# The second graph aggregation in plain float32 instead of two fp16 parts

### Which function is being tuned?

```python
def gat_conv(x, edge_index, W, a_src, a_dst, bias, heads, out_ch, concat):
    ...
    xl = (x @ W).reshape(n, heads, out_ch)
    ...
    e = jax.nn.leaky_relu(alpha_src[src] + alpha_dst[dst], 0.2)
    m = jax.ops.segment_max(e, dst, num_segments=n)
    e = jnp.exp(e - m[dst])
    s = jax.ops.segment_sum(e, dst, num_segments=n)
    alpha = e / (s[dst] + 1e-16)
    msg = xl[src] * alpha[:, :, None]
    out = jax.ops.segment_sum(msg, dst, num_segments=n)
    ...
    return out + bias
...
h1 = h
h = gat_conv(h, edge_index, W2, a_src2, a_dst2, b2, 1, OUT_DIM, False)
h = layer_norm(h, g2, be2)
h = h + (h1 @ Wr2 + br2)
```

### Which lines change?

The rows are kept as one float32 tile `xl` instead of two fp16 parts, the bias is added where the projection evicts them, and the aggregation multiplies the float32 weights directly. The ring of weights grows from three to six, and the loop over the steps ends one turn earlier. The softmax weights of a target sum to one after the division, so a bias added to every row comes out as a bias of the result.

```diff
-def aggregate_pairs_phase(nc, name, c, cols, shift_dram, ctot_dram, xl_hi, xl_lo, xl_unscale, rows, bias, gain, shift_row, more):
+def aggregate_one_phase(nc, name, c, cols, shift_dram, ctot_dram, xl, rows, gain, shift_row, more):
...
-        NC, CW = NT // 2, 2 * P
+        NC, CW, RING = NT // 2, 2 * P, 6
...
-        weight = ph.sb("weight", [P, 3, CW])
-        p_hi, p_lo = ph.sb("p_hi", [P, 4, CW], F16), ph.sb("p_lo", [P, 4, CW], F16)
...
+        weight = ph.sb("weight", [P, RING, CW])
...
-                        sp.dma_start(bias_row[:, :], bias.partition_broadcast(P)).then_inc(bias_in, 16)
...
-                def first_part(n):
-                    act.wait_ge(weight_s, n + 1)
-                    if n >= 4:
-
-                        act.wait_ge(used, n - 3)
-                    act.activation(p_hi[:, n % 4, :], weight[:, n % 3, :], ACT.Copy).then_inc(hi_s, 1)
...
-                    v.scalar_tensor_tensor(out=weight[:, n % 3, :], in0=e[:, n % 2, :], scalar=1.0,
+                    if n >= RING:
+                        v.wait_ge(used, n - RING + 1)
+                    v.scalar_tensor_tensor(out=weight[:, n % RING, :], in0=e[:, n % 2, :], scalar=1.0,
                                            in1=counts[:, n % 4, :], op0=ALU.min, op1=ALU.mult).then_inc(weight_s, 1)
 
-                def second_part(n):
-                    v.wait_ge(hi_s, n + 1)
-                    v.tensor_tensor(p_lo[:, n % 4, :], weight[:, n % 3, :], p_hi[:, n % 4, :], ALU.subtract)\
-                        .then_inc(lo_s, 1)
...
-                    for b in range(2):
-                        small_n.done(v.tensor_scalar(inverse[:, u, b, :], total[:, u, :], xl_unscale[:, b:b + 1], None,
-                                                     ALU.mult))
-                    small_n.wait()
                     for k in range(2):
                         for b in range(2):
...
-                            v.scalar_tensor_tensor(out=y[:, u, k, here], in0=acc[:, u, k, b, 0:half],
-                                                   scalar=inverse[:, u, b, k:k + 1], in1=bias_row[:, here],
-                                                   op0=ALU.mult, op1=ALU.add).then_inc(out_s, 1)
+                            v.tensor_scalar(y[:, u, k, b * half:(b + 1) * half], acc[:, u, k, b, 0:half], total[:, u, k:k + 1], None,
+                                            ALU.mult).then_inc(out_s, 1)
...
-                    pe.wait_ge(lo_s, n + 1)
+                    pe.wait_ge(weight_s, n + 1)
...
                         for b, (at, w) in enumerate(cut):
-                            for pa, xb in ((p_hi, xl_hi), (p_hi, xl_lo), (p_lo, xl_hi)):
-                                last = pe.matmul(acc[:, i % 2, k, b, 0:w], pa[:, n % 4, k * P:(k + 1) * P],
-                                                 xb[:, s, at:at + w], start=s == 0 and pa is p_hi and xb is xl_hi,
-                                                 stop=s == NT - 1 and pa is p_lo)
+                            last = pe.matmul(acc[:, i % 2, k, b, 0:w], weight[:, n % RING, k * P:(k + 1) * P],
+                                             xl[:, s, at:at + w], start=s == 0, stop=s == NT - 1)
                     last.then_inc(used, 1)
...
-        jobs += [(by_block(g["W2"], j * half, j * half + half), half, "parts",
-                  lambda t, j=j: (half_row(xl_hi, t, j), half_row(xl_lo, t, j), 1, XL2_FACTOR, xl2_unscale[:, j:j + 1]))
-                 for j in range(2)]
+        jobs += [(by_block(g["W2"], j * half, j * half + half), half, "biased",
+                  lambda t, j=j: (half_row(xl, t, j), bias2[:, j * half:j * half + half], 1)) for j in range(2)]
         project_pair_phase(nc, "proj2", f_hi, f_lo, h_unscale, kb2, jobs, most,
                            beside=lambda ph: Maxima(ph, 1, ident, cols2, src_rows, no_edge_dram, shifts),
-                           ones=(xl_hi, xl_lo, [half]))
+                           ones=(xl, None, [half]), row_load=((bias2, g["b2"]),))
```

More of the change, by code:

```diff
@@ L2521, in aggregate_pairs_phase @@
         larger, e = ph.sb("larger", [P, 2, CW]), ph.sb("e", [P, 2, CW])
-        weight = ph.sb("weight", [P, 3, CW])
-        p_hi, p_lo = ph.sb("p_hi", [P, 4, CW], F16), ph.sb("p_lo", [P, 4, CW], F16)
-        total, inverse = ph.sb("total", [P, 2, 2]), ph.sb("inverse", [P, 2, 2, 2])
-        bias_row = ph.sb("bias", [P, c])
+        weight = ph.sb("weight", [P, RING, CW])
+        total = ph.sb("total", [P, 2, 2])
         vec = ph.sb("vec", [P, 3, c])
@@ L2529, in aggregate_pairs_phase @@
         acc = ph.ps("acc", [P, 2, 2, 2, 512])
-        more_s, e_made, larger_s, weight_s, hi_s, lo_s, used, small, out_s, bias_in, shift_in, vec_in, vec_made = (ph.sem(x) for x in (
-            "more", "e_made", "larger", "weight", "hi", "lo", "used", "small", "out", "bias_in", "shift_in", "vec_in", "vec_made"))
+        more_s, e_made, larger_s, weight_s, used, small, out_s, shift_in, vec_in, vec_made = (ph.sem(x) for x in (
+            "more", "e_made", "larger", "weight", "used", "small", "out", "shift_in", "vec_in", "vec_made"))
         counts_in = [ph.sem(f"counts_in{k}") for k in range(4)]
@@ L2565, in _ @@
                         .then_inc(e_made, 1)
-                    if n:
-                        first_part(n - 1)
                     if i and s == 9:
                         norm.deviation(act, 2 * (i - 1), 2)
-                first_part(len(steps) - 1)
                 norm.deviation(act, 2 * (NC - 1), 2)
@@ L2591, in weigh @@
                     v.wait_ge(counts_in[n % 4], (n // 4 + 1) * 16)
-                    v.scalar_tensor_tensor(out=weight[:, n % 3, :], in0=e[:, n % 2, :], scalar=1.0,
+                    if n >= RING:
+                        v.wait_ge(used, n - RING + 1)
+                    v.scalar_tensor_tensor(out=weight[:, n % RING, :], in0=e[:, n % 2, :], scalar=1.0,
                                            in1=counts[:, n % 4, :], op0=ALU.min, op1=ALU.mult).then_inc(weight_s, 1)
-                def second_part(n):
-                    v.wait_ge(hi_s, n + 1)
-                    v.tensor_tensor(p_lo[:, n % 4, :], weight[:, n % 3, :], p_hi[:, n % 4, :], ALU.subtract)\
-                        .then_inc(lo_s, 1)
                 small_n = Steps(v, small)
                 def finish(g):
-                    if g == 0:
-                        v.wait_ge(bias_in, 16)
                     if g >= 2:
@@ L2613, in finish @@
                     small_n.wait()
-                    for b in range(2):
-                        small_n.done(v.tensor_scalar(inverse[:, u, b, :], total[:, u, :], xl_unscale[:, b:b + 1], None,
-                                                     ALU.mult))
-                    small_n.wait()
                     for k in range(2):
                         for b in range(2):
-                            here = slice(b * half, (b + 1) * half)
-                            v.scalar_tensor_tensor(out=y[:, u, k, here], in0=acc[:, u, k, b, 0:half],
-                                                   scalar=inverse[:, u, b, k:k + 1], in1=bias_row[:, here],
-                                                   op0=ALU.mult, op1=ALU.add).then_inc(out_s, 1)
+                            v.tensor_scalar(y[:, u, k, b * half:(b + 1) * half], acc[:, u, k, b, 0:half], total[:, u, k:k + 1], None,
+                                            ALU.mult).then_inc(out_s, 1)
                 def tile_stats(g, k):
@@ L2650, in between @@
                             norm_step(i - 2, k, s - 2)
-                for n in range(len(steps) + 2):
+                for n in range(len(steps) + 1):
                     if n < len(steps):
                         find_larger(n)
-                    if n > 1:
-                        second_part(n - 2)
                     if 0 < n <= len(steps):
@@ L2707, in gat_layers @@
         cols, cols2 = right_of(ctx, "cols", [P, NT, 2 * heads]), right_of(ctx, "cols2", [P, NT, 2])
-        xl2_unscale = right_of(ctx, "xl2_unscale", [P, 2])
         wr_top = right_of(ctx, "wr_top", [P, 2])
@@ L2745, in gat_layers @@
         kept.close()
-        xl_hi, xl_lo = (right_of(right, f"xm{k}", [P, NT, D + 2], F16) for k in range(2))
+        xl, bias2 = right_of(right, "xm", [P, NT, D + 2]), right_of(right, "bias2", [P, D])
         def half_row(x, t, j):
@@ L2754, in gat_layers @@
                                  rows[:, t, j * half:j * half + half], 1)) for j in range(2)]
-        jobs += [(by_block(g["W2"], j * half, j * half + half), half, "parts",
-                  lambda t, j=j: (half_row(xl_hi, t, j), half_row(xl_lo, t, j), 1, XL2_FACTOR, xl2_unscale[:, j:j + 1]))
-                 for j in range(2)]
+        jobs += [(by_block(g["W2"], j * half, j * half + half), half, "biased",
+                  lambda t, j=j: (half_row(xl, t, j), bias2[:, j * half:j * half + half], 1)) for j in range(2)]
         project_pair_phase(nc, "proj2", f_hi, f_lo, h_unscale, kb2, jobs, most,
```

(5 more changed lines are left out.)

### Where does the old version spend its time?

The page is one execution under the profiler, slowest core; times in us unless marked ns, Lnnn a source line. Parts: engine busy times, 40 slices in busy tenths (PEclk is TensorE's granted clock), DMA queues, the critical chain, the costliest instruction groups (busy, mean ns, idle before and its releaser), DMA issues. The chain is left out here.

```text
span 4686.3 us, 69991 instructions
## 1 busy us (share of the span) xinstructions
PE 4115.3 (88%) x26985; PEld 2729.8 (58%) x26985; DVE 2326.4 (50%) x4559; ACT 1136.9 (24%) x2193; POOL 180.1 (4%) x222
## 2 busy tenths in 40 slices
PE   3995999999995899999999798699769859879997
PEld 1663555555553455555555687247535448767777
DVE  7985333333334433333333545468833743367774
ACT  5551111111111110111111222004401411137772
POOL 0000000000000000000000000000000000022220
PEclk9997999999997999999999899899989959989999
DMA  3762112111111111111110111212121214243322
GB/s 95 146 151 62 55 54 54 52 51 51 53 52 46 44 51 52 54 54 53 52 52 19 55 41 58 99 50 84 56 106 49 81 39 129 79 90 70 69 47 91
DMA packets 309962, 309.94 MB, mean 66 GB/s; under 512 B 175123, under 2 KB 266203, under 8 KB 309518
## 3 DMA queue, kind: packets, MB, share of 16 engines
q1 hardware_dynamic: 173934, 214.03, 16.2%
q10 hardware_dynamic: 125584, 41.09, 4.1%
q0 software_dynamic: 10128, 50.35, 3.1%
HBM read 237.08 MB, written 68.20 MB: 65 GB/s over the span
## 5 line engine op out<-in xcount | busy, mean ns | idle before, releaser
L1018 PE MATMUL rgcn_sums<-rgcn_counts,x_part 128*128 128x512 f16 (+1 forms) x5760 | 1022.3, 339 | 5.2 <-issue 5.2
L1018 PEld LDWEIGHTS rgcn_sums<-rgcn_counts,x_part 128*128 128x128 f16 x5760 | 560.9, 98 | 458.4 <-issue 7.5
L990 PE MATMUL rgcn_prod<-w_hi,rgcn_m_hi 128*128 128x384 f16 x2160 | 705.4, 327 | 18.2 <-DVE rows L1093 18.2
L990 PE MATMUL rgcn_prod<-w_lo,rgcn_m_hi 128*128 128x384 f16 x2160 | 705.4, 327 | 0.0
L990 PE MATMUL rgcn_prod<-w_hi,rgcn_m_lo 128*128 128x384 f16 x2160 | 705.2, 326 | 0.0
L1048 ACT ACTIVATE rgcn_m_hi<-rgcn_mean 128x512 f16<-128x512 f32 (+1 forms) x324 | 173.0, 551 | 1724.5 <-DVE rgcn_mean L1082 1631.6
L1093 DVE SCALAR_TENSOR_TENSOR rows<-rgcn_prod,rgcn_unscale,rows 128x384 f32<-128x384 f32 x360 | 221.8, 617 | 567.3 <-PE rgcn_prod L990 567.2
L1082 DVE TENSOR_TENSOR rgcn_mean<-rgcn_sums,rgcn_inv 128x512 f32<-128x512 f32 (+1 forms) x288 | 161.0, 587 | 670.2 <-PE rgcn_sums L1018 660.3
L990 PEld LDWEIGHTS rgcn_prod<-w_hi,rgcn_m_hi 128*128 128x128 f16 x2160 | 211.7, 98 | 160.1 <-DVE rows L1093 19.7
L990 PEld LDWEIGHTS rgcn_prod<-w_hi,rgcn_m_lo 128*128 128x128 f16 x2160 | 211.7, 98 | 140.3 <-issue 1.0
L990 PEld LDWEIGHTS rgcn_prod<-w_lo,rgcn_m_hi 128*128 128x128 f16 x2160 | 211.6, 98 | 140.3 <-issue 0.8
(11 more groups left out here) (418 smaller groups left out, 6748.9 us busy)
## 6 DMA issues: line engine op xcount, KB each, us to landing
rgcn_counts<-edge_counts SPq DMA_DIRECT2D x320, 128.0 KB, 2.1
w_raw<-L_gnn_W POOLq DMA_DIRECT2D x16, 2304.0 KB, 9.4
edge_counts<-adj_stage ACTq DMA_DIRECT2D x80, 320.0 KB, 4.0
proj_none<-no_edge SPq DMA_DIRECT2D x20, 640.0 KB, 4.1
experts_raw<-L_ffn_W SPq DMA_DIRECT2D x8, 1152.0 KB, 5.7
rgcn_counts<-edge_counts SPq DMA_DIRECT2D x160, 56.5 KB, 1.8
rgcn_inv<-inverse_degrees POOLq DMA_DIRECT2D x32, 256.0 KB, 3.4
attn_qk<-qk_hi SPq DMA_DIRECT2D x12, 640.0 KB, 3.0
```

Of the source, the lines that this page charges most:

```text
L990: last = pe.matmul(prod[h][:, 0:HD], a[k][:, f, at], b[w_k][:, f, half(h)], start=f == 0 and b is w_hi and a is m_hi, stop=f == KB - 1 and ...
L1018: last = pe.matmul(sums[f][:, 0:width(c)], part[:, s, f * P:(f + 1) * P], counts[:, s % CS, 0:width(c)], start=s == 0 and part is x_hi, st ...
```

### How long did it take before?

| | before |
|---|---|
| median of three runs | 4695.01 us |
| the profiled execution | 4687.97 us |
| its span in the trace | 4686.3 us |
| TensorE matmul busy | 4115.3 us (88%) |
| VectorE busy | 2326.4 us (50%) |
| ScalarE busy | 1136.9 us (24%) |
| matmuls of the second aggregation (L2683) | 600, first start 3643.9 us, last start 3755.1 us |

### Did it help?

The kernel needs nearly the same time, 0.28% more.

| | before | after |
|---|---|---|
| median of nine runs each | 4694.05 us | 4707.48 us (4704.3 to 4710.64) |
| ratio after / before, 95% interval | | 1.0028, 1.0018 to 1.0038 |
| the profiled execution | 4687.97 us | 4707.53 us |
| its span in the trace | 4686.3 us | 4705.9 us |
| the stage: first `larger` to the first VectorE instruction of the next stage | 3640.10 to 3771.28, 131.2 us | 3644.11 to 3791.56, 147.5 us |

The change makes the kernel 13.4 us slower by the medians; the interval of the ratio allows 8.4 to 17.8 us. The two profiled executions lie 19.6 us apart, of which 4.0 us had come about before the stage began: in the first aggregation, whose code is the same on both sides, the changed kernel is already 4.3 us later (its last `larger` starts at 3366.2 before, at 3370.5 after). So the stage is compared by its own length, which grew by 16.3 us.

What follows compares the result with a forecast made beforehand. The prediction took TensorE to bound the second aggregation at 130.6 us, 19 us more than before; 19 - 0.9 - 1.9 - 1 gave about 15 us slower, 4710 us, 8 times in 10 between 4703 and 4716.

Steps and rivals of the forecast that it cites:

- VectorE stops being the limit: Second aggregation: a ScalarE copy and a VectorE subtraction, 0.42 us each, leave every step, so VectorE no longer limits.
- the slow start: Start of the second aggregation's matmuls: 24 took 6.1 us where 3.9 would do at full clock, so 2.2 us more.
- A float32 matmul of 385 columns costs two instructions of 321 ns: Second aggregation on TensorE: 215 ns at 258 columns scaled to 321 ns; 400 such instructions take 128.4 us.
- The first matmul comes about 0.9 us earlier: Start of the second aggregation: the first matmul waits for two operations fewer, giving back about 0.9 us.
- The last rows are finished 1.9 us sooner after the last matmul: End of the second aggregation: with six weights in the ring, the last rows finish at once instead of 1.9 us later.
- Perhaps 1 us from small operations and the projection's end: Small operations at the end and the projection's shorter last eviction give back perhaps 1 us.
- The rival, float32 as cheap per product as three fp16 matmuls: Second aggregation: float32 matmuls of 385 columns cost about 483 ns, TensorE needs 98.8 us, kernel near 4682 us; faster 0.04.
- The rival's other number, VectorE at about 100 us beside TensorE: Second aggregation, in the same rival: VectorE needs about 100 us beside TensorE's 98.8 us; faster 0.04.

### Why was the prediction right, and where it was loose?

**The main cause.** The second aggregation (the stage: 50 steps, from its first operation on VectorE to the first one of the next stage) became slower because TensorE, not VectorE, sets its length after the change, and four plain float32 matmuls take more of TensorE than the twelve fp16 ones they replace: 2.59 us a step against 1.96 (twelve at 163 ns, their spacing in full stretches). What shows it is one run that changed only the multiplication: on the new order of the work, with each float32 matmul replaced by three fp16 ones (the low parts left out), the stage fell from 147.5 to 117.0 us and the kernel to 4672.24 us, 16.3 us ahead of the kernel before (4688.58 us in the same set of runs).

The two halves of the change by the length of the stage. The upper left is the whole kernel before, which also has a ring of three weights and a longer finish of the rows; on the lower left only the copy and the subtraction were put back:

| | with the copy and subtraction of the parts | without them |
|---|---|---|
| three fp16 products | 131.2 us (the kernel before) | 117.0 us |
| float32 | 147.5 us | 147.5 us (the kernel after) |

Taking the parts' work away, with the rest of the new order, is worth 14.2 us while TensorE multiplies fp16, 10.4 of them in TensorE's stretch; how much of that is the copy and the subtraction alone was not run. Once TensorE multiplies float32, the copy and the subtraction are worth nothing. The change lifted one limit, VectorE, and put a higher one, TensorE's float32 matmuls, in its place.

Point by point:

- *VectorE stops being the limit.* Right. After the slow start (the first matmuls, below the full clock) TensorE is busy for 20 of 20 us up to the end of its work, VectorE for 14.26 of 20 late in the stage where it had been at 19.39.
- *A float32 matmul of 385 columns costs two instructions of 321 ns, scaled from the first aggregation's 258 columns.* Right but for the size: 324 ns, from the 2.59 us between two weights, so 1 us more on the stage. The 3 ns come from the reading and not from the scaling. The 215 ns of the first aggregation were 20 us divided by 93 instructions, and such a count includes those that only reach into the window. The timeline gives the spacing:

```profile
3199.77 20.39 PE L2504 MATMUL agg_banks<-gat_xl,agg_weight 128*128 128x258 f32 x93
```

20.39 us less the 0.38 of the last one, in 92 gaps, is 217.5 ns, and scaled by 385/258 that is 324.6. In the same way the 161 ns read for fp16 are 163. With the slow start at 2.1 us (2.2 predicted), TensorE's stretch, from its first matmul to the end of its last, grew by 20.0 us, from 111.6 to 131.6, where 19 was forecast.

- *The first matmul comes about 0.9 us earlier.* Right: 3.8 us after the stage's first operation on VectorE before, 2.9 us after.
- *The last rows are finished 1.9 us sooner after the last matmul.* Right in size (1.9 us became 0.1). The reason given, six weights in the ring, was not needed: in one execution with a ring of three TensorE waited only for the first weight, the last-but-one rows still ended before the last matmul, and the stage took 147.1 us.
- *Perhaps 1 us from small operations and the projection's end.* Too small: 1.7 us. The finishing took 12.9 us instead of 13.9, up to the next stage, 0.6 of it a shorter pause between the stages; from the start of the projection's last matmul to the stage's first operation 14.2 instead of 14.9.

The sum of the terms as measured is 20.0 - 0.9 - 1.8 - 1.0 - 0.7 = 15.6 us, by the two traces, against 15 predicted; the two misses, 1.0 us too little for TensorE and 0.7 us too little given back, nearly cancel. The medians say 13.4, with an interval of 8.4 to 17.8 us that holds 15.6 too. In the later runs the two float32 variants that also had a stage of about 147 us ended 17.9 us (parts' work put back) and 19.4 us (ring of three, one execution) behind the kernel before; the changed kernel was not among them. Whether the 2 us are more than scatter was not settled.

- *The rival, float32 as cheap per product as three fp16 matmuls.* It fell: 647 ns against 490 (three at 163). The Trainium skill's page "FP8 and Floating Point Precision", section "TensorE Precision Notes", says that true float32 takes four passes through the array. This case's trace agrees in time: two instructions of 324 ns are 3.97 times an fp16 matmul's 163 ns. So the time of four fp16 matmuls replaced that of three.
- *The rival's other number, VectorE at about 100 us beside TensorE.* It was read wrongly, twice. It is a sum over groups of instructions that overlap: VectorE's busy time in the changed stage is 91.3 us. And 10.5 of these lie after the last matmul, so that 80.8 are left up to there. With float32r operands, which need one instruction for each product, the whole stage took 102.2 us and the kernel 4657.83, 14 us less than with three fp16 products.

### What carries over to other kernels?

Before a split into parts is given up, price both sides in the same stage: the operations that make the parts only count while the engine that makes them is the limit, and the matmuls that replace the split count from the moment they are. Here four fp16 matmuls' time replaced three's, and the relief of VectorE could not show behind it. When the busy time of an engine is used as a floor for another one's stretch, take it from a window and not from a sum of groups, and take out what it does before the first and after the last instruction of that stretch. Read the time of one instruction from a stretch of the timeline: a window's count includes instructions that only reach into it.

### What did the runs show of the hardware?

With float32r operands, back to back at the full clock (1.00), matmuls of 384 and 386 columns were spaced 178 ns apart, where fp16 ones of the same widths were spaced 163. The kernel before has float32r matmuls of other widths in its attention stages, also at 1.00 and with a new weight for each (the trace prints the type as f32):

```profile
3950.29 0.63 PE L2924 MATMUL qk_prod<-attn_f,qk_w_hi 128*128 128x512 f32 x2
...
3954.49 0.63 PE L2924 MATMUL qk_prod<-attn_f,qk_w_hi 128*128 128x512 f32 x2
...
3969.45 0.40 PE L2924 MATMUL qk_prod<-attn_f,qk_w_hi 128*128 128x256 f32 x2
...
3970.87 0.40 PE L2924 MATMUL qk_prod<-attn_f,qk_w_hi 128*128 128x256 f32 x2
```

Between the first two lines 18 matmuls of 512 columns start, 233 ns apart; between the last two 12 of 256 columns, 118 ns apart. That is 0.46 ns a column at all three widths, against 0.42 for fp16, so the 161 ns forecast for a float32r matmul of 385 columns did not fit the trace of the kernel before either. The weight loads beside them are recorded at 186 ns or more at each width. As matmuls of 256 columns come every 118 ns all the same, the load does not set the pace; why a float32r column costs some 8% more than an fp16 one stays open.

The Trainium skill's page "TensorE: Matmul & The Clock Gate", section "Weight-path perf modes — Fast Weight Load (FWL) and DoubleRow", says that the faster load is not used for float32. The loads here fit that: 192 ns for a float32 load in the changed kernel, 98 ns in fp16; in which mode a load ran, the traces do not show. In the changed kernel the 192 ns lie within the 324 ns from one matmul to the next.

In the run with float32r the granted clock, averaged over windows of 20 us, stood between its two levels (1.2 and 2.4 GHz) at 0.67 to 0.74, while TensorE was busy for 9.19 to 14.40 of 20 us. The kernel was still the fastest of all, since VectorE set its length. The shorter pauses of the kernel before did not bring the clock down: late in its stage TensorE was busy for 16.54 to 18.06 of 20 us, and the clock stayed at 1.00. With float32 and no pauses it was 1.00 too.
